# A graph layer with gathers on one core: TensorE without idle products between the chunks

### What is the reference?

```python
h = feats * rsqrt(deg_out)[:, None]                            # [12500, 256]
m = segment_sum(h[src], dst, num_segments=n) * rsqrt(deg_in)[:, None]   # the gathers
x = m @ W_gc + b_gc + feats @ W_res + b_res
y = x + moe_ff(x, Wg, bg, w1, b1, w2, b2)      # top-2 of 64 experts, 256 -> 512 -> 256
r = batchnorm(y) * gamma + beta
out = layernorm(feats + r)
```

### Which lines change?

The 14 idle products of a slot are no longer made, in all 98 tiles. The order of everything else, the data and the semaphores stay as they are. The matrices of zeros are still there, since `begin` and `end` of a tile use them.

```diff
@@ aggregate
-        BUSY = (TURN_AT, PRODUCT_AT, LIST_AT)
         DX = D + X
-        IDLE = 1
@@ in the block of TensorE
-                def idle_turns():
-                    for _ in range(IDLE):
-                        nc.tensor.matmul(ps[:, 7, :], none[:, :], none_w[:, :], start=False, stop=False)
-
@@ the loop over tiles and chunks
                                          got[:, c % RING, :], start=False, stop=False).then_inc(summed, 1)
                         if k in STEPS_AT:
                             step(k, t)
-                        if k not in BUSY:
-                            idle_turns()
                         if t == 1 and k == TURN_AT:
```

### Where does the old version spend its time?

How to read it: one execution, slowest core, us unless ns; L and a number is a source line. 1 busy time by engine, 2 the same in 40 slices (tenths; PEclk the granted TensorE clock), 3 DMA queues, 4 the chain that set the end, 5 groups by cost and what they waited for, 6 DMA issues and landing times. The chain is left out here.

```text
span 3911.4 us, 59150 instructions
## 1 busy us (share of the span) xinstructions
PE 3000.7 (77%) x14820; PEld 2155.1 (55%) x14953; DVE 1922.1 (49%) x6500; ACT 1122.8 (29%) x2723; POOL 2094.2 (54%) x2177
## 2 busy tenths in 40 slices
PE   4735778787887887777777787777799999999650
PEld 3523444454544444444554454445598888889540
DVE  6971344434434433444444344434555555555487
ACT  4950111111121111111111111112344444444228
POOL 3006666666666666666666666665255555555400
PEclk8867888888888888888888888888799999999885
DMA  8534344343434434343433434333444454444477
GB/s 354 199 131 126 104 113 115 105 117 107 115 106 116 116 107 117 105 117 106 114 107 115 115 107 115 107 107 100 132 145 134 140 168 134 148 142 136 121 256 221
DMA packets 288800, 522.30 MB, mean 134 GB/s; under 512 B 44699, under 2 KB 189982, under 8 KB 285968
## 3 DMA queue, kind: packets, MB, share of 16 engines
q0 software_dynamic: 102048, 274.24, 25.2%
q1 hardware_dynamic: 183888, 207.62, 16.5%
q10 hardware_dynamic: 2720, 38.64, 2.3%
HBM read 404.64 MB, written 120.48 MB: 134 GB/s over the span
## 5 line engine op out<-in xcount | busy, mean ns | idle before, releaser
L1163 POOL DMA_INDIRECT work<-h_table,src_cols x1661 | 1580.7, 952 | 1063.9 <-issue 417.7
L1483 PE MATMUL ps<-work 128*128 128x257 f32 x3322 | 1204.5, 440 | 267.9 <-issue 255.8
L1483 PEld LDWEIGHTS ps<-work 128*128 128x128 f32 x3322 | 693.7, 219 | 668.5 <-issue 521.2
L1183 DVE TENSOR_TENSOR work<-rel_cols,ps 128x1152 f32<-128x1152 f32 x196 | 251.2, 1282 | 1114.9 <-PE ps L1483 827.6
L1380 PE MATMUL ps<-none_w,none 128*128 128x512 bf16 x1271 | 546.4, 430 | 92.7 <-issue 90.4
L1733 PEld LDWEIGHTS ps<-xst,work 128*128 128x128 f32 x3648 | 443.4, 192 | 29.6 <-issue 18.5
L1733 PE MATMUL ps<-xst,work 128*128 128x128 f32 x3648 | 447.4, 276 | 12.2 <-issue 12.2
L1616 POOL DMA_INDIRECT picked<-ys,places x232 | 254.2, 1096 | 359.8 <-DVE ys L1686 322.7
L1740 PE MATMUL ps<-work,hid 128*128 128x256 f32 x1824 | 437.1, 383 | 3.6 <-ACT hid L1597 2.5
L1597 ACT ACTIVATE hid<-ps,b_cols 128x128 f32<-128x128 f32 x912 | 300.3, 367 | 200.7 <-PE ps L1733 138.9
L1740 PEld LDWEIGHTS ps<-work,hid 128*128 128x128 f32 x1824 | 329.0, 190 | 49.9 <-ACT hid L1597 12.5
(11 more groups left out here) (271 smaller groups left out, 3584.8 us busy)
## 6 DMA issues: line engine op xcount, KB each, us to landing
work<-in_L_gnn_w_dram SPq DMA_DIRECT2D x128, 512.0 KB
work<-h_table,src_cols POOLq DMA_INDIRECT x1661
picked<-acc ACTq DMA_DIRECT2D x1, 25088.0 KB, 102.2
pk<-picked SPq DMA_DIRECT2D x14, 1792.0 KB
m_base<-acc ACTq DMA_DIRECT2D x1, 12642.0 KB, 37.1
acc<-m_base SPq DMA_DIRECT2D x14, 903.0 KB
x_rows<-acc SPq DMA_DIRECT2D x98, 129.0 KB
x_beta<-xr_x SPq DMA_DIRECT2D x98, 128.0 KB
```

Source lines behind the costliest of these rows:

```text
L1163: pool.indirect_dma_start(out=got[:, c % RING, 0:D], out_offset=None, in_=h_table[:, :], in_offset=bass.IndirectOffsetOnAxis(ap=src_cols[: ...
L1183: nc.vector.tensor_tensor(hot[:, (2 * t + h) % HOTS, 0:b - a, :], rel_cols[:, a:b].unsqueeze(2).broadcast_to([P, b - a, P]), lanes.unsquee ...
L1483: nc.tensor.matmul(ps_flat[:, bank(t, k, w[0])], hot[:, (2 * t + (k >= HALF)) % HOTS, k % HALF if k >= HALF else k, :], got[:, c % RING, : ...
```

### How fast was the old version?

| | before |
|---|---|
| time, median of 3 runs | 3911.17 us (3910.72 to 3914.07) |
| the profiled execution's own time | 3913.15 us |
| its span | 3911.4 us |
| TensorE matmuls busy (PE) | 3000.7 us, 77% |
| TensorE weight loads (PEld) | 2155.1 us, 55% |
| VectorE / ScalarE / GpSimd busy | 1922.1 / 1122.8 / 2094.2 us |
| chunk products L1483, busy / idle just before them | 1204.5 / 267.9 us, x3322 |
| idle products L1380, busy / idle just before them | 546.4 / 92.7 us, x1271 |
| mean granted TensorE clock, whole span | 0.861 |

### What did the forecast say?

Gather issue rate, gather landings and TensorE's lateness behind them were taken to share the bound. Some 13 us more product waits, perhaps as much again for the shorter queue, gave 3925 us, 8 times in 10 between 3865 and 3985.

### Did it help?

About level: a run takes 0.24% less time than it did.

| | before | after |
|---|---|---|
| time, median of 21 runs each | 3913.39 us (3909.47 to 3917.73) | 3903.58 us (3899.24 to 3909.96) |
| ratio after / before | | 0.9976, 95% interval 0.9969 to 0.9982 |
| span of the profiled execution | 3911.4 us | 3904.7 us |
| first to last issue of a gather | 293.8 to 2716.5 us: 2422.7 | 294.7 to 2703.0 us: 2408.3 |
| first product of the experts | 2779.7 us | 2760.7 us |

The kernel became 9.8 us faster, 0.24%. The prediction had the other sign. The time lies in its range.

The account below looks back on a forecast made before the run.

Parts of the forecast that it names:

- the other sign: Whole kernel: predicted slower, 3925 us; chance 0.47 of slower by over 0.2%, 0.33 of faster by over 0.2%.
- That one idle product delays the next chunk by 0.22 us at full clock: Gather stage, TensorE: each removed idle product delays the next chunk 0.22 us at full clock, 0.43 us at half.
- That TensorE would break even at a clock of 0.72: Gather stage, TensorE: 13.7 us a tile left at full clock against 19.0 us before, even at a clock of 0.72.
- That the clock would fall to 0.68, so TensorE would need 20.1 us a tile: Gather stage, TensorE: granted clock falls from 0.88 to 0.68, so a tile takes 20.1 us, 6% more.
- That the 209.4 us for which GpSimd waits on a chunk's product would grow by 6%, and by as much again: Gather stage, GpSimd: product waits grow some 13 us, perhaps as much again because the queue ahead of each chunk is shorter.
- The landings as a part of the bound: Gather stage: landing of gathers shares the bound, as TensorE runs dry and waits for them too; no separate size given.
- a case near no change: Gather stage: landings alone end GpSimd's waits, so time hardly changes; a result within 0.2% had chance 0.20.
- The stated rival, a clock of 0.80 and TensorE at 17.1 us a tile: Gather stage: TensorE saves 1.9 us a tile, a quarter reaches gather issue, about 3865 us; faster by over 0.2%: 0.33.

### Why the prediction missed the sign

**The main cause.** TensorE's work is hidden behind the gathers. At full clock it needs 12.8 us a tile: with every second gather left out and all its own work kept, the stage took 1258.1 us. In the changed kernel the same 98 tiles take 2408.3 us, 24.6 us each: 1661 gathers leave GpSimd at a step of 1.25 us each, 2076 us, and it stops for some 330 us besides. Taking away the idle products cut TensorE's busy time from 19.6 to 16.8 us a tile, 274 us in 98 tiles, and the kernel gained 9.8 us, under 4% of that. Chunk products of 64 columns instead of 257 left a stage of 2385.6 us, beside 2386.6 us with all 257 columns and GpSimd at most 12 instead of 24 gathers ahead, 2397.8 us with idle products of 64 columns, and 2409.7 us with two idle products, all measured along with it.

**Where the 9.8 us came from.** They did not come from the columns: idle products of 64 instead of 512 columns, as many as before, gave a ratio of 0.9997 to the kernel before (0.9988 to 1.0006), where taking the products away gave 0.9976. The runs point to the instructions in TensorE's queue: two waits in the place of each idle product, with the array left alone, gave 0.9991 (0.9982 to 1.0000), and the stage was 2423.3 us again (2422.7 before). But that interval touches the changed kernel's, and some 5 us of the stage's difference are the gathers' own duration, so this is likely and not shown.

**That one idle product delays the next chunk by 0.22 us at full clock.** Right within 0.02 us: chunks follow at 0.45 us after and 0.65 us before.

**That TensorE would break even at a clock of 0.72.** Right as arithmetic, and of no use: TensorE's time isn't what the stage takes.

**That the clock would fall to 0.68, so TensorE would need 20.1 us a tile.** This is the step that failed, and with it the sign. The granted clock in the gathers went from 0.84 to 0.79, and TensorE's busy time fell to 16.8 us a tile. The idle products had not held the clock up by much: each record of the clock is at one of two levels, 0.5 or 1, before as after, and the share of time at the higher one went from 69% to 59%, where a mean of 0.68 would have been 36%. The Trainium skill, in "TensorE: Matmul & The Clock Gate", under "What's actually happening", has the same two levels, 1.2 and 2.4 GHz; the traces agree, with records at 0.5 and 1 alone. The doubling of the idle products shows that even a clock held high would have bought nothing: at 0.93 the kernel was 0.33% slower than the kernel before.

**That the 209.4 us for which GpSimd waits on a chunk's product would grow by 6%, and by as much again.** This price hung on the clock and failed with it. These waits fell, to 132.1 us, but GpSimd's idle time that the profile puts down to other releasers grew by 69.0 us. A releaser's name in this stage is a poor guide to what a change of that engine is worth: the sum should have been made from GpSimd's step and the number of gathers.

**The landings as a part of the bound.** The prediction had TensorE run dry and wait for landings, and a case near no change in which they alone end the waits. Where the records show a landing it comes 2.56 us (median) after the gather's issue, and the chunk's product starts 19.1 us after that issue in the changed kernel, 22.3 us in the one before: only 7 of the 1661 products start within 3.5 us of the issue, so TensorE hardly ever waits for data on its way.

**The stated rival, a clock of 0.80 and TensorE at 17.1 us a tile.** Its clock and its TensorE time came true almost to the digit (0.79, 16.8 us). It let a quarter of TensorE's saving through and so gave 3865 us. The stage became 14.4 us shorter, 0.15 us a tile of the 2.8 us saved, a twentieth. After the last gather TensorE had less left to do: its last chunk product started 9.5 us after the last issue instead of 13.9, and the experts' first product came 19.0 us earlier in all.

**What took half of that back.** In the profiled executions the expert stage, whose code is unchanged, took 909.7 us instead of 900.8. It took 899.9 us with idle products of 64 columns, 897.4 with two idle products, 902.1 with waits in their place, but also 901.7 with chunk products of 64 columns and 906.5 with GpSimd at most 12 gathers ahead, and both of these have the changed kernel's shorter TensorE program. So the place of the code is not shown to be the cause; it stays open, as does how far this varies from run to run.

**What stays open.** That two more instructions a place lengthen a stage that waits for gathers is likely but not shown, and why they should is not known. Why a gather's own duration is 949 ns in some kernels and 946 ns in others is open too, and so is what makes GpSimd stop (below).

### What carries over to other kernels?

Before costing a change on one engine, multiply the step of the slowest repeated issue by its count and set it beside the stage: 1661 gathers at 1.25 us are 2076 of 2408 us, and no run that kept all its gathers went below them. Idle products put in to keep a clock up have to be judged by the time of the stage, since here they raised the clock from 0.79 to 0.84 and to 0.93 and the first of them cost 0.24% and a second 0.33%. To learn what hides an engine's work, halve the other engine's work in one run: the answer (2408.3 to 1258.1 us) needs no reading of releasers.

### What the hardware did that was not expected

By these records the engines learn of each other's work late, and all at once. The timeline of the changed kernel, all engines, in one such stretch (start, duration us; idle before and releaser in brackets):

```profile
1499.82 0.38 PE L1394 MATMUL ps<-ident,xr_x 128*128 128x128 f32 x2
1500.04 0.38 PE L1477 MATMUL ps<-work 128*128 128x257 f32 x1
...
1502.49 0.58 PE L1477 MATMUL ps<-work 128*128 128x257 f32 x1 [2.07 <-issue]
...
1504.62 0.59 PE L1477 MATMUL ps<-work 128*128 128x257 f32 x1 [1.54 <-issue]
1505.61 0.95 POOL L1161 DMA_INDIRECT work<-h_table,src_cols  x1 [0.30 <-issue]
...
1507.41 0.59 PE L1477 MATMUL ps<-work 128*128 128x257 f32 x1 [2.21 <-issue]
...
1509.51 1.01 PE L1477 MATMUL ps<-work 128*128 128x257 f32 x2 [1.51 <-issue]
...
1509.67 0.37 ACT L1134 COPY acc<-ps 128x256 f32<-128x256 f32 x1 [10.20 <-remote]
1509.71 1.22 DVE L1181 TENSOR_TENSOR work<-rel_cols,ps 128x1024 f32<-128x1024 f32 x1 [11.15 <-remote]
...
1509.95 0.94 POOL L1161 DMA_INDIRECT work<-h_table,src_cols  x1 [3.40 <-remote]
1510.00 0.58 ACT L1140 COPY turned<-ps 128x512 f32<-128x512 f32 x1
```

ScalarE's copy at 1510.00 waits for nothing later than the transposes of 1499.82; ahead of it stands the copy at 1509.67, whose product ended at 1494.8. For some ten microseconds TensorE starts a pass every 2 us or more, ScalarE and VectorE stand still, and GpSimd alone goes on, until it stops too; then all four move within 0.5 us. ScalarE's copy of a finished 256x320 product starts 13.3 us (median) after that product's recorded end in the changed kernel, 9.3 us in the one before, and 3.8 us where every second gather is left out. It is 12.6 us with waits in the place of the idle products and 6.1 us with two idle products, so it also depends on what TensorE does. The data are not what is late: where the records show a gather's landing it comes 2.56 us (median) after its issue, and the lead of 12 gathers cost nothing. The Trainium skill, in "DMA: Bandwidth & Descriptors", under "Anatomy of one DMA — SWDGE (gpsimd) path", fits 2.0 us plus the bytes over 436 GB/s to a DMA issued from GpSimd; for the 131 KB of a gather that is an estimate of 2.3 us, and the trace agrees within 0.3 us.

GpSimd stands idle for over 1.1 us ahead of 143 gathers in the changed kernel and of 170 before (0.30 us is the usual). In the changed kernel 104 of these stops end within 1 us of the moment at which ScalarE or VectorE starts again after over 4 us. That the late news goes with the rate of the gathers is what the run with half of them suggests (3.8 us, with all of TensorE's work kept); what begins a stretch, and whether GpSimd or its DMAs cause it, was not tried.
